# Attention output projection in the last head pair: from 128-row matmuls in bursts to crossed pairs of 64-row tiles, one third of it behind attention

### What is the reference?

```python
# x: (4, 4096, 1024); 16 heads of 64; circulant(x, c, b) is x @ C + b with a circulant C
def attn(x):
    Q, K, V = circulant(x, wq_c, wq_b), circulant(x, wk_c, wk_b), circulant(x, wv_c, wv_b)
    w = softmax(einsum('bqhd,bkhd->bhqk', Q, K) * 64 ** -0.5)
    return circulant(merge(einsum('bhqk,bkhd->bqhd', w, V)), wo_c, wo_b)   # the O-projection
...
def ffn(x):       # 8 experts, top 2 of each row, F = 1408, and a shared expert of width 2816
    g = silu(einsum('td,edf->etf', x, w_gate)) * einsum('td,edf->etf', x, w_up)
    y = einsum('te,etd->td', combine, einsum('etf,efd->etd', g, w_down))
    return y + swiglu(x, sw_gate, sw_up, sw_down)
...
x = x + attn(layernorm(x))
x = x + ffn(layernorm(x))
```

### What does the change do?

Crossed 64-row pairs over 64 steps, and one chunk moved.

The O-projection of chunks 0 and 1 (tiles T 0 to 7) is now done by `oproj_pair`: each of its 16 slots per tile is a pair of 64-row matmuls, one in either half of the array, that write the two 512-column halves of the output into the two banks of psX; after eight slots the halves are crossed. They are spread over 64 steps, from step 12 of the second chunk on, by eight steps per tile with 2, 2, 2, 2, 3, 3, 2 and 0 slots, and are issued between the scores and the second round of the values. VectorE takes both halves of a tile at the seventh of its eight steps. The O-projection of chunk 2 keeps its 128-row form and moves behind the last step of attention, ahead of the shared expert; VectorE alternates there between inverting the last chunk's sums and adding these blocks. The transposes move to steps 12 to 27 of the fourth chunk, and ScalarE's `rstd2` and VectorE's `norm2` move accordingly.

```diff
+OPJ_AT, TURN_AT = SPC + 12, 3 * SPC + 12
+def oproj_slots(u):
+    w = u - OPJ_AT
+    if not 0 <= w < 64:
+        return 0, ()
+    i = w % 8
+    return w // 8, range(2 * i, 2 * i + 2) if i < 4 else range(*((8, 11), (11, 14), (14, 16), (0, 0))[i - 4])
...
+            def oproj_pair(T, m):
+                ph, dt = m // 8, m % 8
+                if m == 0 and T % 4 == 0:
+                    pe.wait_ge(s_norm, 2 * (NCH * (NPAIR - 1) + T // 4 + 1))
+                    pe.wait_ge(s_wo, 16)
+                if m == 0 and T:
+                    pe.wait_ge(s_jobE, 2 * T)
+                elif m == 0:
+                    pe.wait_ge(s_projE, NJOB * (NPAIR - 1))
+                if m == 8:
+                    pe.wait_ge(s_opH, T + 1)
+                for half in ((0, 1), (1, 0))[ph]:
+                    dh, rows = half ^ ph, slice(64 * half, 64 * half + 64)
+                    mm = pe.matmul(psX[dh][:], outT[rows, dt, T * 128:(T + 1) * 128],
+                                   co_sb[rows, dt, dh * 512:(dh + 1) * 512],
+                                   start=(m == 0), stop=(m == 15), tile_position=(64 * half, 0))
+                    if m == 15:
+                        mm.then_inc(s_job, 1)
+                if m == 7:
+                    mm.then_inc(s_opH, 1)
...
+                else:
+                    T, slots = oproj_slots(u)
+                    for m in slots:
+                        oproj_pair(T, m)
                 if g:
                     values(g - 1, True)
-                if p + 1 == NPAIR:
-                    k, at = u // SPC, u % SPC
-                    if k >= 2 and at in (8, 10, 12, 13):
-                        turn(4 * (k - 2) + (8, 10, 12, 13).index(at))
-                    if k >= 1:
-                        for m in range(oproj_through(at - 1), oproj_through(at)):
-                            oproj(k - 1, m)
+                if p + 1 == NPAIR and turn_at(u) is not None:
+                    turn(turn_at(u))
...
             pe.wait_ge(s_exp, NSTEP)
-            pe.wait_ge(s_jobE, 24)
+            for m in range(64):
+                oproj(2, m)
             for i in range(2 * NFS):
                 shared_unit(0, i)
...
+                if p + 1 == NPAIR:
+                    w = u - OPJ_AT
+                    if 0 <= w < 64 and w % 8 == 6:
+                        oproj_out(w // 8, 0)
+                        oproj_out(w // 8, 1)
...
+            last = NCH * NPAIR - 1
+            copy_out(last)
+            for i in range(8):
+                invert(last, i // 4, i % 4)
+                oproj_out(8 + i // 2, i % 2)
+            normalize(last, 0)
+            normalize(last, 1)
+            shared_prod(0, 0)
...
```

More of the change, by code:

```diff
@@ L72, in oproj_job, with turn_at @@
 def oproj_job(T, dh):
-    c = T // 4
-    return (0, 12, 24, 32)[c] + 2 * (T % 4) + dh
+    return 2 * T + dh + (8 if T >= 8 else 0)
 def transpose_job(T):
[L80 to L86, removed]
+    return 16 + T if T < 8 else 32 + T
+OPJ_AT, TURN_AT = SPC + 12, 3 * SPC + 12
[5 more added lines that the diff above has]
+    return w // 8, range(2 * i, 2 * i + 2) if i < 4 else range(*((8, 11), (11, 14), (14, 16), (0, 0))[i - 4])
+def turn_at(u):
+    w = u - TURN_AT
+    if w < 8:
+        return w // 2 if w >= 0 and w % 2 == 0 else None
+    return 4 + (w - 9) // 2 if w < 17 and w % 2 else None
 def build_program():
@@ L257, in build_program @@
         s_pvH, s_projH = sem("pvH"), sem("projH")
+        s_opH = sem("opH")
         s_cpA, s_cpB, s_rec, s_norm = sem("cpA"), sem("cpB"), sem("rec"), sem("norm")
@@ L675, in oproj @@
                 if dt == 0:
[L676 to L679, removed]
+                    pe.wait_ge(s_jobE, n - 1)
                 mm = pe.matmul(psX[n % 2][:], outT[:, dt, T * 128:(T + 1) * 128],
@@ L732, in shared_unit @@
                 pg, pu = psGU[(2 * u) % 4], psGU[(2 * u + 1) % 4]
+                if h == 0 and i < 2:
+                    pe.wait_ge(s_jobE, 24)
                 if i % 4 == 0:
@@ L907, in scalar_program @@
                                scale=0.125).then_inc(s_exp, 1)
[L908 to L911, removed]
+                if g - (NSTEP - SPP) in (OPJ_AT + 36, OPJ_AT + 68):
+                    rstd2((g - (NSTEP - SPP) - OPJ_AT - 36) // 32)
             rstd2(2)
@@ L1033, in oproj_out @@
                     dve.wait_ge(s_xb, T + 1)
-                dve.wait_ge(s_job, n + 1)
+                dve.wait_ge(s_job, 2 * T + 2 if T < 8 else n + 1)
                 dve.tensor_tensor(xt, xt, psX[n % 2][:], ALU.add).then_inc(s_jobE, 1)
@@ L1194, in vector_program @@
             dve.wait_ge(s_const, 3)
-            for g in range(NSTEP + 16):
+            for g in range(NSTEP):
                 p, u, k, at = g // SPP, g % SPP, g // SPC - 1, g % SPC
@@ L1205, in vector_program @@
                     normalize(k, 0 if at == 7 else 1)
[L1206 to L1225, removed]
+                if p + 1 == NPAIR:
[3 more added lines that the diff above has]
+                        oproj_out(w // 8, 1)
+                    for c in range(2):
+                        if 0 <= w - 38 - 32 * c < 4:
+                            norm2(4 * c + w - 38 - 32 * c)
+                    if turn_at(u) is not None:
+                        turn_out(turn_at(u))
+            last = NCH * NPAIR - 1
[6 more added lines that the diff above has]
+            shared_prod(0, 0)
+            shared_prod(0, 1)
+            norm2(8)
+            norm2(9)
+            shared_prod(0, 2)
+            norm2(10)
+            norm2(11)
+            shared_prod(0, 3)
             for T in range(12, NTO):
```

### Where does the old version spend its time?

How to read it: one execution, slowest core, us unless ns; L and a number is a source line. 1 busy time by engine, 2 the same in 40 slices (tenths; PEclk the granted TensorE clock), 3 DMA queues, 4 the chain that set the end, 5 groups by cost and what they waited for, 6 DMA issues and landing times.

```text
span 2427.3 us, 52053 instructions; the slowest of 8 cores (2407.0 to 2427.3 us)
## 1 busy us (share of the span) xinstructions
PE 2272.5 (94%) x19662; PEld 1322.7 (54%) x19749; DVE 793.0 (33%) x1183; ACT 1234.3 (51%) x1466; POOL 317.4 (13%) x447
## 2 busy tenths in 40 slices
PE   5899989999999999989998999989999999999779
PEld 3555454545455555533343446767777777754334
DVE  7444424444343444336641211111111111114421
ACT  6799989999999999976321101111111111111100
POOL 1011111111111111221105000100100000002200
PEclk9999999999999999999999999999999999999899
DMA  8566988575656556741389469999999999958941
GB/s 254 100 86 123 158 147 96 75 92 79 90 82 86 85 68 91 140 93 70 106 152 219 90 193 327 333 335 308 325 325 325 326 326 328 304 140 171 219 116 57
DMA packets 94924, 427.29 MB, mean 176 GB/s; under 512 B 10576, under 2 KB 10592, under 8 KB 82784
## 3 DMA queue, kind: packets, MB, share of 16 engines
q0 software_dynamic: 56624, 329.05, 60.6%
q1 hardware_dynamic: 38064, 94.91, 11.8%
HBM read 482.66 MB, written 122.68 MB: 249 GB/s over the span
## 4 chain that ended last, share of the span: by engine, by line
PE 79%; DMA 9%; issue 5%; DVE 4%; ACT 2%; POOL 0%; DVEq 0%; SPq 0%; ACTq 0%; another core or an unknown queue 0%; POOLq 0%
PE psO L664 17%; PE psS L646 8%; PE psGU L784 8%; PE psGU L791 8%; PE psD L808 8%; PE psD L760 6%; PE psP L620 6%; PE psGU L738 5%; PE psGU L745 4%; PE psP L626 4%; DMA wS<-sgu 3%; DMA ysd<-yb 3%; PE psX L680 2%; ACT PT L906 1%; DMA wuR<-wub,widx 1%
## 5 line engine op out<-in xcount | busy, mean ns | idle before, releaser
L906 ACT ACTIVATE PT<-psS 128x1024 bf16<-128x1024 f32 x1024 | 981.0, 1032 | 109.4 <-PE psS L646 102.4
L664 PE MATMUL psO<-PT,Vp 64*128 64x512 bf16 x4096 | 643.8, 378 | 17.9 <-DVE osb L1012 15.7
L918 ACT ACTIVATE gs_sb<-psGU 128x512 bf16<-128x512 f32 x226 | 130.0, 575 | 731.5 <-PE psGU L784 420.8
L646 PE MATMUL psS<-QTp,KTp 64*128 64x512 bf16 x2048 | 404.8, 378 | 16.9 <-ACT PT L906 4.9
L664 PEld LDWEIGHTS psO<-PT,Vp 64*128 64x128 bf16 x4096 | 225.9, 93 | 210.6 <-issue 164.5
L1076 DVE TENSOR_TENSOR prodR<-psGU,gs_sb 128x512 bf16<-128x512 f32 x138 | 89.3, 647 | 574.2 <-PE psGU L791 539.2
L784 PE MATMUL psGU<-xsT,wgR 128*128 128x256 bf16 x2024 | 245.1, 274 | 3.9 <-DMA wuR<-wub,widx 3.9
L791 PE MATMUL psGU<-xsT,wuR 128*128 128x256 bf16 x2024 | 243.5, 273 | 0.0
L808 PE MATMUL psD<-wdR,prodR 128*128 128x512 bf16 x989 | 222.0, 384 | 12.5 <-issue 5.8
L1020 DVE RECIPROCAL invl<-osb 64x128 f32<-64x128 f32 x256 | 221.4, 912 | 3.1
L646 PEld LDWEIGHTS psS<-QTp,KTp 64*128 64x128 bf16 x2048 | 121.5, 93 | 180.9 <-issue 122.8
(11 more groups left out here) (148 smaller groups left out, 1444.7 us busy)
## 6 DMA issues: line engine op xcount, KB each, us to landing
wgb<-wg POOLq DMA_DIRECT2D x64, 352.0 KB, 4.8
wub<-wu POOLq DMA_DIRECT2D x64, 352.0 KB, 5.4
wdb<-wd POOLq DMA_DIRECT2D x88, 256.0 KB, 4.3
wS<-sgu POOLq DMA_DIRECT2D x22, 1024.0 KB, 13.9
xst<-xf SPq DMA_DIRECT2D x32, 512.0 KB, 6.0
xsd<-zt SPq DMA_DIRECT2D x1, 11776.0 KB, 128.5
xsN<-xsd SPq DMA_DIRECT2D x23, 512.0 KB, 23.0
ysd<-yb SPq DMA_DIRECT2D x46, 256.0 KB, 19.0
```

The costliest lines, as they stand in the source:

```text
L646: mm = pe.matmul(psS[g % 2][:, h * 512:(h + 1) * 512], KTp[b][rows, kt * 128:(kt + 1) * 128], QTp[b][rows, c * 512:(c + 1) * 512], start=T ...
L664: mm = pe.matmul(psO[:, o:o + 512], Vp[b][rows, kt, 64 * head:64 * head + 128], PT[rows, g % NPT, o:o + 512], start=(kt == 0 and not secon ...
L906: act.activation(PT[:, g % NPT, :], psS[g % 2][:], AF.Exp, bias=-12.0, scale=0.125).then_inc(s_exp, 1)
```

### How fast was the old version?

| | before |
|---|---|
| median of 3 runs (lowest to highest) | 2430.13 us (2427.72 to 2430.14) |
| profiled execution, its own time | 2428.92 us |
| its span (slowest core, from the first to the last instruction) | 2427.3 us |
| TensorE (PE) busy | 2272.5 us, 94% |
| ScalarE (ACT) busy | 1234.3 us, 51% |
| VectorE (DVE) busy | 793.0 us, 33% |
| first and last start of the exponentials (L906) | 94.0 and 1181.8 us |
| first and last start of O-projection matmuls (L680) | 1057.8 and 1214.6 us |

### Faster or slower?

The edit hardly moved the run time (-0.37%).

| | before | after |
|---|---|---|
| median (6 runs each, side by side) | 2428.93 us | 2420.07 us (2419.41 to 2423.8) |
| ratio, 95% interval | | 0.9963 [0.9951, 0.9976] |
| span of the profiled execution | 2427.3 us | 2418.8 us |
| PE, ACT, DVE busy | 2272.5, 1234.3, 793.0 us | 2264.0, 1234.5, 792.4 us |
| attention from step 44 on, then to the shared expert (core of the page) | 131.6 us | 106.2 + 18.0 us |

The change is faster by 8.9 us (5.8 to 11.9). One run is timed on its slowest core, and the cores differ by over 10 us in one execution (2403.1 to 2418.8 us), so the change is read from a stretch that all eight cores repeat: from the scores of step 44 of the last pair, where the change begins, to the first matmul of the shared expert. Its median over the cores is 131.6 us before and 124.5 us after, 7.1 us less; single cores lie within 1.3 us of it.

What follows compares the result with a forecast made beforehand. ScalarE's exponentials and TensorE were taken to bound the kernel in turn; 31 us less in the stretch against about 17 us added behind attention starts the shared expert 14 us earlier, giving 2416 us, between 2409 and 2425.

Steps and rivals of the forecast that it cites:

- bursts of 1.73 us a step: Last pair before the change: steps with three or four O-projection matmuls last 1.73 us, limited by TensorE.
- the gain in attention: From step 44 to the shared expert: the stretch falls from 130.6 to about 99 us, 31 less.
- the price behind it: Third chunk's O-projection behind attention: eighth block ends near 17 us, so that much is added before the shared expert.
- The tile: Eight attention steps per O-projection tile: 8.5 us plus a handover, 9.3 us per tile, 74 us for eight.
- the hand-over of psX: Between tiles: banks return after add, statistics, add, 2.07 us, against 1.4 us of other TensorE work; 0.7 us more.
- A step without slots: Scores and values of one attention step, without O-projection: 0.64 us, counted eight times per tile.
- the way to lose: At handovers: VectorE's copies, inversions, norms precede adds, TensorE's clock falls; 2 us more per tile, 2432 us; slower 0.05.
- The stretch behind attention: Third chunk after attention: VectorE alternates inversion, add and statistics, 2.3 us a block; eighth block ends near 17 us.
- the stretch before: Old kernel, step 44 to the shared expert: read as 1187.0 - 1056.4 = 130.6 us.
- the last 20 steps, chunk changes and tail: End of attention: last 20 steps near 0.95 us each, 19 us; chunk changes and the tail 6 us.

### Why the change was faster, and why by less than forecast

**The main cause is the form of the matmuls.** Crossed pairs of 64-row matmuls fit between scores and values that are 64-row matmuls too, without a gap. The measure is the stretch from step 44 of the last head pair, where the change begins, to the first matmul of the shared expert: 131.6 us before and 124.5 us after. With everything else of the change kept and only the form put back to 128 rows it took 133.8 us, and the kernel was not faster than before (1.0023, interval 1.0000 to 1.0045). A step with two slots grew from 1.08 to 1.29 us and one with three from 1.30 to 1.51, 0.21 us for two changes of form. The Trainium skill, TensorEngine Tiling (Array Packing), section Key Properties, says that "Mode switching requires drain". The trace agrees, with about 0.1 us at each change. That it is the drain which takes the 0.1 us, and not the loading of weights across both halves, no run here separates.

**Without the pairs the other two parts bring nothing.** Moving the third chunk behind attention, done alone, made the stretch 2.3 us longer (131.6 to 133.9 us): attention ended 15.6 us earlier, but behind it the same 64 matmuls took 18 us. Spreading the first two chunks and issuing them ahead of the second round of values then changed nothing as long as they had 128 rows (133.8 us). So -7.1 = +2.3 - 0.1 - 9.3 us. Why spreading alone brought nothing was not measured by itself. The traces show items on both sides: at a chunk change TensorE's wait for VectorE's copy fell from 2.21 to 1.33 us, as the adds of a burst no longer stand ahead of the copy; but the form changes in 56 steps instead of 36, and each new tile waits 0.81 us or more for psX. The wait of 2.21 us in the timeline of the kernel before:

```profile
1091.71 1.72 PE L664 MATMUL psO<-PT,Vp 64*128 64x512 bf16 x6 [2.21 <-DVE osb L1012]
```

**The forecast's steps.** That bursts of 1.73 us a step were bound by TensorE, with changes of form in them, was right. That the gain in attention would be 31 us and the price behind it 17, for 2416 us, was right in sign and too large: attention got 25.3 us shorter, the price was 18.0, and the kernel took 2420.07 us, within the stated range of 2409 to 2425. Attention after step 44 took 106.2 us and not 99. Three terms were mis-sized:

- The tile. It was put at 9.3 us, of which 0.7 for the hand-over of psX (8.5 + 0.7 is 9.2), and a usual one took 9.88. TensorE stood idle for 0.95 us at a hand-over, and from the scores to the O-projection it took 1.34 us (1070.47 to 1071.81) instead of 0.22, so the hand-over cost 1.1. A step without slots was counted at 0.64 us and took 0.76; there the second round of values starts 0.33 us after the scores instead of following at 0.22, and by the program it waits for the first round, with only the scores between them. Without the fifth tile's wait and the chunk changes the eight tiles took 78.1 us instead of 74, 4.1 more (84.8 us in all, less 3.7 for the fifth tile and 3.0 for two chunk changes).
- The fifth tile's wait for the chunk's normalization wasn't in the sum at all. It was 3.23 us, 2.3 more than a usual hand-over, and the clock behind it fell to its 1.2 GHz level (granted 0.50), which cost another 1.4 us: that tile lasted 11.31 us where others without a chunk change lasted 9.88. VectorE was the cause: it was busy without a break from 1090.86 to 1104.86 us with adds, statistics, inversions and, last, the normalization that TensorE waited for. The forecast had this only as the way to lose.
- The stretch behind attention took 18.0 us instead of 17. VectorE sets the pace there, as forecast, with inversion (0.95 us), add (0.69) and statistics (0.69) for each block against 1.73 us of matmuls; but a block took 2.65 us on average (1173.46 to 1184.06 for four) and not 2.3.

Against this stand a reading error in the other direction (the stretch before was counted from the scores of step 45 and was 0.9 us too short) and the last 20 steps, chunk changes and tail, 24.5 us instead of 25. Unrounded, the forecast's sum is 130.6 - 99 - 17 = 14.6 us; 14.6 - 4.1 - 3.7 - 1.0 + 0.9 + 0.5 = 7.2 us, and the stretch measured 7.1. That the whole time came closer, 4 us off, is in part luck: 2 us of its gain lie outside the stretch, where the forecast had nothing.

**The waits are what the change still loses.** With the adds ahead of the statistics, the normalization a step earlier and the adds behind attention ahead of the inversions, TensorE's waits fell (0.95 to 0.17 us a hand-over, 3.23 to 1.59 at the fifth tile, 18.0 to 13.6 us for the stretch behind attention), the stretch from step 44 to 112.9 us, and the kernel to 0.9935 (0.9919 to 0.9951) of the time before.

**What stays open.** The 8.9 us of the median are 2 us more than the stretch gives, within the interval of 5.8 to 11.9. In the profiles the rest of the kernel, from the shared expert on, was 5 us shorter after the change (mean over the cores 1229.0 against 1234.0 us). But the kernel with 128-row slots has the very same program there and took 1236.5 us, so executions of one program differ by as much there, and nothing is to be read from it. The crossed pairs alone, in the bursts of before, were not run. An estimate from these rows: 54 burst steps would save 0.2 us each, 11 us, and up to twelve hand-overs of 1.1 us would stand against it. So whether the spreading is needed once the pairs are there is not shown.

### What carries over to other kernels?

In a loop whose matmuls use row tiles, give a filler the same tile form: here a switch to 128 rows and back cost about 0.2 us a step, and with it the spreading of the filler brought nothing. When TensorE takes over a shared PSUM bank, order the other engine so that the operation that frees the bank comes first and statistics later, and look at what else stands in its queue just then. Work moved behind a busy stage is paid at the pace of the engine that drains it there, so count that engine before TensorE.

### What did the runs show of the hardware that was not expected?

- A pair of 64-row matmuls in both halves of the array adds about 0.21 us, as does one 128-row matmul; only changes between the forms cost extra, about 0.1 us each, whatever the number of matmuls between them (two or three).
- TensorE's granted clock fell to the 1.2 GHz level (0.50) behind a wait of 3.23 us amid steps in which it was busy 7.93 of 8.00 us, on all eight cores (1.00 ahead of it), and was back at 0.99 three microseconds later (on one core after 6.8 us, which is the core whose stretch is 1.3 us longer). Behind a wait of 1.59 us, with the waits cut, it stayed at 1.00 on all eight cores.
- Behind waits in between, the clock did either: behind 2.84 us, at the fifth tile with 128-row slots, it fell on five cores and not on three, whose stretch is 132.4 to 132.5 us instead of 133.8 to 134.0; behind the 2.21 us of the two chunk changes of the kernel before it fell 9 times of 16. The length of the wait alone doesn't tell. The Trainium skill, TensorE: Matmul & The Clock Gate, section What's actually happening, says "the default state is throttled, and activity releases the throttle". The falls and the returns agree with it.
- Two executions of identical code behind attention differed by 7 us in the mean over the cores, and the cores of one execution by over 10 us, while the stretch ahead of it repeated within 2 us from core to core.
